# At most two scattered sends of rows under way, counted by one semaphore for each expert choice

### Which function is being tuned?

```python
# L0: windowed attention with its FFN, x is (8, 512, 128), 4096 tokens
h = rmsnorm(x, norm2_w)
x = x + (gelu(h @ ffn_w1 + ffn_b1) @ ffn_w2 + ffn_b2)
...
# L0: mixture of experts, top 2 of 8
logits = xt @ gate_w.T
idx = top_k(softmax(logits) + gate_b, 2)[1]
cw = sum(one_hot(idx, 8) * weights[..., None], axis=1)
h1 = einsum('td,efd->etf', xt, w1) + b1[:, None, :]
h3 = einsum('td,efd->etf', xt, w3) + b3[:, None, :]
y = einsum('etf,edf->etd', swiglu(h1 * h3), w2) + b2[:, None, :]
out = einsum('te,etd->td', cw, y) + shared
```

### What does the change do?

One semaphore `sent` becomes two, `sent_a` for the first choice and `sent_b` for the second. Ahead of the send of tile g (g over 0) GpSimd waits until all g earlier sends of the same choice have landed. The two places that waited for `sent` wait for both.

```diff
-        "... zero0 zero1 sent wb0 ..."
+        "... zero0 zero1 sent_a sent_b wb0 ..."
...
+        def rows_sent(eng):
+            for name in ("sent_a", "sent_b"):
+                eng.wait_ge(sem[name], 16 * TILES)
...
                     if j == 0:
-                        sp.wait_ge(sem["sent"], 16 * 2 * TILES)
+                        rows_sent(sp)
...
                     for k in range(2):
+                        name = ("sent_a", "sent_b")[k]
+                        if g:
+                            pool.wait_ge(sem[name], 16 * g)
                         pool.indirect_dma_start(XS0D, bass.IndirectOffsetOnAxis(POS[0][:, k, g:g + 1], 0), XN[:, g, :],
-                                                None).then_inc(sem["sent"], 16)
+                                                None).then_inc(sem[name], 16)
...
                     if b == 0:
-                        dve.wait_ge(sem["sent"], 16 * 2 * TILES)
+                        rows_sent(dve)
```

### What did one profiled run look like?

How to read it: one execution, slowest core, us unless ns; L and a number is a source line. 1 busy time by engine, 2 the same in 40 slices (tenths; PEclk the granted TensorE clock), 3 DMA queues, 4 the chain that set the end, 5 groups by cost and what they waited for, 6 DMA issues and landing times.

```text
span 1390.1 us, 16106 instructions
## 1 busy us (share of the span) xinstructions
PE 985.1 (71%) x5318; PEld 527.6 (38%) x5318; DVE 886.0 (64%) x1405; ACT 652.1 (47%) x965; POOL 592.6 (43%) x569
## 2 busy tenths in 40 slices
PE   6363468878778223557777777899997867787784
PEld 5231234435444111223222322588884322323231
DVE  6662776565666226989696575666666785666761
ACT  3221245554545130324636666544434746566574
POOL 6277537676764253574145665000002640506210
PEclk9977689898989655567769797999999988989899
DMA  7614345656454528042134262555555153434400
GB/s 248 244 46 123 113 126 145 167 150 157 130 149 132 74 35 108 12 76 46 23 52 85 43 111 36 174 194 195 196 201 92 45 82 42 62 54 62 70 16 17
DMA packets 90765, 143.58 MB, mean 103 GB/s; under 512 B 17721, under 2 KB 48058, under 8 KB 90682
## 3 DMA queue, kind: packets, MB, share of 16 engines
q1 hardware_dynamic: 82010, 124.97, 37.9%
q0 software_dynamic: 8192, 16.79, 5.1%
q10 hardware_dynamic: 480, 0.79, 0.4%
HBM read 58.17 MB, written 40.37 MB: 71 GB/s over the span
## 4 chain that ended last, share of the span: by engine, by line
PE 31%; DVE 10%; ACT 9%; DMA 6%; issue 4%; SPq 3%; POOL 3%; ACTq 0%; DVEq 0%; POOLq 0%
PE PS L916 7%; PE PS L875 6%; ACT P L983 5%; PE PS L935 4%; DMA KS<-MAG 4%; PE PS L893 4%; PE PS L855 3%; SPq L489 3%; DVE MX L1697 3%; PE PS L839 3%; PE PS L673 1%; ACT MAG L983 1%; PE PS L678 1%; POOL YG L1281 1%; PE PS L900 1%
## 5 line engine op out<-in xcount | busy, mean ns | idle before, releaser
L1697 DVE TENSOR_REDUCE MX<-PS 128x2 f32<-128x1024 f32 x256 | 306.9, 1223 | 159.2 <-PE PS L855 153.3
L983 ACT ACTIVATE P<-PS 128x1024 f32<-128x1024 f32 x256 | 262.2, 1024 | 199.8 <-PE PS L893 196.2
L855 PE MATMUL PS<-KS,QS 62*128 62x512 f32 x512 | 145.2, 565 | 76.2 <-DVE MX L1697 44.0
L1281 POOL DMA_INDIRECT A<-Y1D,POS x64 | 61.7, 964 | 276.3 <-DMA Y1D<-YE 184.8
L893 PE MATMUL PS<-QS,KS 64*128 64x512 f32 x512 | 126.7, 491 | 72.7 <-ACT P L983 61.3
L875 PE MATMUL PS<-P,V 128*32 128x512 f32 x1024 | 159.4, 699 | 0.1
L855 PEld LDWEIGHTS PS<-KS,QS 62*128 62x128 f32 x512 | 55.9, 216 | 228.5 <-DVE MX L1697 99.5
L916 PE MATMUL PS<-XRH,WH 128*128 128x512 f32 (+1 forms) x276 | 103.1, 415 | 1.3 <-DVE A L1632 1.3
L893 PEld LDWEIGHTS PS<-QS,KS 64*128 64x128 f32 x512 | 55.8, 214 | 121.3 <-ACT P L983 101.9
L772 PE MATMUL PS<-XST,WB 128*128 128x512 f32 x184 | 100.1, 687 | 0.0
L1300 POOL DMA_INDIRECT XS1D<-XN,POS x64 | 63.2, 988 | 63.4 <-DVE MX L1697 41.7
(11 more groups left out here) (213 smaller groups left out, 1837.5 us busy)
## 6 DMA issues: line engine op xcount, KB each, us to landing
WH<-W1SD SPq DMA_DIRECT2D x23, 704.0 KB, 5.0
WS<-WD SPq DMA_DIRECT2D x64, 200.0 KB, 4.3
QS<-EH SPq DMA_DIRECT2D x64, 128.0 KB, 4.2
KS<-EH SPq DMA_DIRECT2D x60, 128.0 KB, 5.8
WB<-in_wb SPq DMA_DIRECT2D x23, 322.0 KB, 2.9
XS<-XS0D SPq DMA_DIRECT2D x23, 256.0 KB, 4.0
Y0D<-YE SPq DMA_DIRECT2D x23, 256.0 KB, 4.2
XS<-XS1D SPq DMA_DIRECT2D x23, 256.0 KB, 3.7
```

The source lines that it names most:

```text
L855: signal(pe.matmul(PS[:, s % 4, :], QS[rows, u % 3, hp, 128 * t:128 * t + 128], KS[rows, u % 3, hp, :], start=True, stop=True), "ms")
L983: act.activation(*a, **k).then_inc(sem[name], 1)
L1281: pool.indirect_dma_start(dst[:, k, t, :], None, src, bass.IndirectOffsetOnAxis(pos[:, k, g:g + 1], 0)).then_inc(sem[name], 16)
L1697: go("mx", dve.tensor_reduce(MX[:, u % 2, t].rearrange("p (o h) -> p o h", o=2)[:, :, hp], PS[:, s % 4 - 1:s % 4 + 1, :], AX.X, ALU.max))
```

### How long did it take before?

| what | value |
| --- | --- |
| median of 3 runs | 1396.98 us (1393.03 to 1399.45) |
| the profiled execution's own time | 1391.92 us |
| its span in the trace | 1390.1 us |
| busy share PE / DVE / ACT / POOL | 71% / 64% / 47% / 43% |
| the 64 sends (L1248) | 65.7 us busy, 1027 ns each, 44.1 us idle before them |
| indirect DMA queue (q0) over the span | 8192 packets, 16.79 MB, 5.1% of 16 engines |

### Did it help?

The kernel now needs 0.64% more time.

| | before | after |
| --- | --- | --- |
| median of 29 runs each, side by side | 1393.31 us | 1401.37 us |
| ratio, 95% interval | | 1.0064 (1.0049 to 1.0078) |
| the profiled execution's own time | 1391.92 us | 1396.0 us |
| its span | 1390.1 us | 1394.2 us |
| split difference (SPL) begins on GpSimd | 123.70 us | 125.50 us |

The kernel is slower by 0.64%, which is 8.9 us of 1393.31; the ratio leaves disturbed runs out, so it is not the quotient of the two medians. Of the page after, the span and the row of the sends: GpSimd's idle time before the sends is 54.6 us, of which "issue" ends 31.3; before it was 44.3, of which "issue" ended 44.1. The rest is now ended by landings.

What follows compares the result with a forecast made beforehand. GpSimd's sends were taken to set the pace from 70.8 to 158.8 us. About 2 us for the wake and 3 to 5 us for crowd and tail made 5 to 7 us; 5 us carried gave 1402 us, range 1394 to 1411.

Steps and rivals of the forecast that it cites:

- in two places: Sends lost on GpSimd delay SyncE's store of halves and spreading transfers (127.67 us), and the first sorted-rows load (158.79 us).
- the wake: Restarting GpSimd after a landing in the quiet stretch: 0.05 to 0.1 us a pair, about 2 us in 27 pairs.
- for both: Sends beside the spreading transfers plus the crowd's decaying tail: 3 to 5 us together, since fewer queued sends should land sooner.
- its tail: Sends while the crowd of spreading transfers decays: another 1.5 us lost.
- The forecast's own two parts: Before the discount: about 4 us lost in some 9 us of crowded sends, and 1.5 us in the decaying tail.
- I carry 5 us: Of 5 to 7 us later at the end of the sends, most but not all reaches the kernel's end: 5 us.
- The rival way: In the crowded stretch, spread and next staged weights land sooner for VectorE and ScalarE, worth 2 to 3 us: 1394 us.

### Why was the prediction right in direction and in the end of its path, and short in size?

The forecast was 5 us more on a median of 1396.98 us, so 1402 us, in a range of 1394 to 1411; it gave 0.61 to a change within 0.5% and 0.30 to slower by more. Measured were 1401.37 us and a ratio of 1.0064 (1.0049 to 1.0078). That 1402 and 1401.37 lie so close is owed in part to the base: side by side, the kernel before took 1393.31 us, so the change cost 8.9 us by the ratio, not 5, and the outcome was the one given 0.30.

**The main cause.** With two sends under way, a send to the sorted places may start only when the one two places before has landed, and starts 0.2 to 0.3 us after that (one issued at 127.47 us landed 4.7 us later, and the next start was at 132.41). While other transfers fill the DMA engines, from about 128 to 146 us, a landing takes up to 4.7 us, and two sends take only 2.52 us to issue. GpSimd stands for 7.15 us there, over its usual gaps of 0.30 us, the first load of sorted rows slips from 158.79 to 167.59 us, TensorE waits 11.60 us for it in place of 3.46, and the delay goes through to the end. With the waits kept and four sends allowed under way the ratio was 0.9984 (0.9955 to 1.0013) and the load started at 159.76 us: neither the waits nor the extra semaphores cost anything that these times can show. With the waits only on the seven tiles sent in the busy stretch it was 1.0054 (1.0028 to 1.0080); with the waits everywhere else it was 1.0012 (0.9983 to 1.0041). That the delay goes on by way of the load of sorted rows is read from the trace, where TensorE stands for them; GpSimd's second split difference, behind the last send, is 8.83 us late too (157.45 to 166.28), and no run parts the two.

**"The sends set the pace, and what they lose is lost on the path, in two places."** Right for the second place: the first load of sorted rows. The first place was the store of the split weights and the spreading transfers behind it. It is worth nothing by itself in the trace: they left 1.81 us later, VectorE's first use of the spread weights came 0.76 us later, and by 162 us VectorE was level with before.

**"In the quiet stretch a pair costs 0.05 to 0.1 us more for the wake, 2 us in all."** The sum was about right, the reason wrong. A wait that is met costs nothing: the gap between sends stayed 0.30 us. The split difference came 1.80 us later. A later first send is 0.44 us of it, and two single late landings (3.1 and 3.4 us) are 1.73, with idle times of 0.91 and 1.42 us where 0.30 is usual; the sends themselves took 0.3 us less. As the forecast said, a landing of 2.2 us and the 0.3 us behind it just fit into the 2.52 us of two sends, so there is hardly any room for a late one. The Trainium skill, page "DMA: Bandwidth & Descriptors", section "Anatomy of one DMA — SWDGE (gpsimd) path", gives a DMA issued by GpSimd a fixed part of about 2.0 us and 436 GB/s on top; for a tile of 64 KB that is an estimate of 2.15 us. The trace agrees with 2.2 us in the quiet stretch.

**"Fewer sends in the queue should shorten each landing there, so 3 to 5 us for both" (the busy stretch and its tail).** This is the step that failed; the term measured 7.0 us (8.80 late at the load, less 1.80 at the split difference). The landings did not get shorter: 4.4 us in the median before, 4.6 after, and 4.4 again with four under way. Even with one send under way they took 3.6 to 4.3 us. Most of the crowd in the DMA engines is not of the sends' making. With the spreading transfers cut to a quarter of their rows, the stalls fell from 7.65 to 3.8 us and the landings at 135 to 145 us from 3.5 to 2.5 us in the median. The forecast's own two parts, 4 and 1.5 us with no discount, would have come nearer, but the tail was too small as well: the first two stalls made 4.8 us, the three behind them 2.8, and the sends themselves took 0.6 us less.

**"Most of it should reach the end, but not all: I carry 5 us."** All of it reached the end, as far as the intervals can tell. 8.8 us late made 8.9 us (6.8 to 10.9); with the waits in the busy stretch alone, 6.5 late made 7.5 (3.9 to 11.1; 1.0054 of 1393.23); and with only one send under way for eight sends, 19.6 us late made 19.1 (1.0137, interval 1.0097 to 1.0178). The engines run their items in a fixed order there, so an idle share of 38% on VectorE (150 to 470 us, before) took up nothing that shows.

**The rival way, "holding the sends back lands the spread weights sooner", at 1394 us.** It exists and is covered. VectorE's wait for the spread weights fell from 4.83 to 3.41 us and it caught up about 1 us, but then it stood 11.76 us behind TensorE, for the sorted rows. What is early ahead of a later wait was worth nothing here.

### What carries over to other kernels?

A cap on transfers under way has to be judged by the landing time in the busiest stretch it covers, not by the median over all of them: the cap times the issue time must exceed the slowest landing and the time from there to the next start. Here that time is about 0.3 us: two sends (2.52 us) just cover a quiet landing (2.2 us) and not a crowded one (4.6 us), and four sends (5.04 us) cover nearly all, with one wait of 0.12 us over the usual gap behind a landing of 4.9. In a fixed order of items, ask which wait ends last behind the delay; here a delay there arrived whole, and what VectorE gained ahead of it was lost.

### What did the runs show of the hardware that was not expected?

**The throttle's clock hides a delay in a single pair of profiles.** The two profiled spans differ by 4.1 us, not by 8.9. After the change the first gather of the second layer was 9.8 us late, and the first statistics of its third batch 6.0 us late. Before and in between, the same matmuls ran at different granted clocks. The windows view, for the same work before and then after (columns: stretch, length, busy of PE, PEld, DVE, ACT, POOL, then the granted clock, DMA share, GB/s):

```profile
540.00:571.00 31.00, 22.84 (x56) 10.16 (x56) 22.14 (x41) 9.87 (x15) 11.17 (x13) 0.50 0.47 60
```

```profile
549.00:577.00 28.00, 19.28 (x56) 9.25 (x56) 22.18 (x41) 9.91 (x15) 10.84 (x13) 0.62 0.50 65
```

And the chain of that stretch, before and then after (start, duration, piece): two matmuls take 2.09 us at the lower level (0.50, 1.2 GHz) and 1.14 us when the clock has risen (1.00, 2.4 GHz, over 565.6 to 566.8 us).

```profile
557.47 2.09 PE PS L839 x2
...
560.72 2.07 PE PS L839 x2
```

```profile
565.62 1.14 PE PS L843 x2
...
567.92 1.12 PE PS L843 x2
```

With a third pair (2.06 and 1.56 us) these make 2.4 us of the 2.7 us by which the lag shrank there, from 8.7 to 6.0 us. A second step, from 6.4 to 4.0 us, came with a granted clock of 0.96 at 671 to 695 us where the same work had 0.78 at 664 to 691 us. TensorE had been idle for 30 us and then busy for 10.3 us (before) and 9.2 us (after) of 40 ahead of the first stretch; no run shows why the clock rose in one and not in the other. A single execution can also lie off the other way: the kernel with waits outside the busy stretch had a span of 1384.3 us in its profile and a median of 1394.85 us in its runs. A difference of half a per cent needs the repeated times; the profile shows where the delay enters.

**Landing time follows the traffic of the moment far more than the number of sends under way.** A send of 64 KB landed in 2.2 us at a DMA share of 0.12 to 0.15 and in 4.6 us at a share of 0.95 (128 to 134 us). The Trainium skill, page "DMA: Bandwidth & Descriptors", section "Latency and other measured facts", puts the access to HBM at 0.2 us on average and 2 us at high load, and says that a lighter load makes the fixed cost smaller. The trace agrees in direction; the rise is 2.4 us here, where the two figures differ by 1.8; no run here parts the access from waiting in the DMA engines' queues.
